# A vision tower's kernel with its 64 images written out instead of looped over

## What was changed

The loops of `images` (run by TensorE, ScalarE, GpSimd and VectorE) and of SyncE's program become loops of the Python that writes the program. All 64 images are written out on every engine, and each wait's number and each address is a constant. The order of the work is the same.

```diff
@@
         def images(eng, body):
 
 
-            body(0, 0, True, 2)
-            with eng.Fori(1, B - 3, 2) as i:
-                body(i, 1, False, 2)
-                body(i + 1, 0, False, 2)
-            for left in (2, 1, 0):
-                body(B - 1 - left, (B - 1 - left) % 2, False, left)
+            for b in range(B):
+                body(b, b % 2, b == 0, min(B - 1 - b, 2))
@@
-            full(0, 0, False)
-            with sp.Fori(1, B - 3, 2) as i:
-                full(i, 1, True)
-                full(i + 1, 0, True)
-            full(B - 3, 1, True)
+            for b in range(B - 2):
+                full(b, b % 2, b > 0)
             spread_q(B - 1, 1)
```

## What the kernel has to compute

```python
h = tok(x)                                   # 64 x 196 x 192
dots = q @ k.T * scale; se = dots.mean(heads); dots[diagonal] = -inf
keep = the top int(n * 0.75) of each row
attn = softmax(where(keep, dots, -inf) + se)
h = h + (attn @ v) @ w_out + b_out           # x of this layer: layernorm(h)
X = l2_normalize(layernorm(h)); logits = X @ l2_normalize(slots) * scale
D, C = softmax over tokens, softmax over slots
h = h + C @ (gelu((D.T @ X) @ W_down + b_down) @ W_up + b_up)
```

## Where the time went without the edit

| | us |
|---|---|
| median of 3 runs | 5102.94 |
| span of the profiled execution | 5104.9 |
| VectorE (DVE) busy | 4858.5 (95%) |
| TensorE (PE) busy | 4706.4 (92%) |
| ScalarE (ACT) busy | 3031.7 (59%) |
| GpSimd (POOL) busy | 2894.8 (57%) |
| MATCH_REPLACE8, 7296 times | 2436.9 |
| MAX8, 7296 times | 2205.1 |

### Its profile

The page is one execution under the profiler, slowest core; times in us unless marked ns, Lnnn a source line. Parts: engine busy times, 40 slices in busy tenths (PEclk is TensorE's granted clock), DMA queues, the critical chain, the costliest instruction groups (busy, mean ns, idle before and its releaser), DMA issues.

```text
span 5104.9 us, 109972 instructions
## 1 busy us (share of the span) xinstructions
PE 4706.4 (92%) x28684; PEld 3948.8 (77%) x28684; DVE 4858.5 (95%) x25009; ACT 3031.7 (59%) x8460; POOL 2894.8 (57%) x4758
## 2 busy tenths in 40 slices
PE   5899999999999999999999999999999999999995
PEld 4787887787887787787778777778777877878873
DVE  2899999999999999999999999999999999999996
ACT  2466566566566566566566566566565565665653
POOL 2555655655655655655655655555556556555553
PEclk8999999999999999999999999999999999999996
DMA  3121121111111112112112112112111211211110
GB/s 80 24 31 24 27 29 22 27 26 27 27 26 27 27 23 30 27 23 30 27 23 30 27 23 31 27 23 30 27 23 29 29 23 27 31 22 27 26 18 3
DMA packets 322794, 137.80 MB, mean 27 GB/s; under 512 B 222382, under 2 KB 321620, under 8 KB 321876
## 3 DMA queue, kind: packets, MB, share of 16 engines
q1 hardware_dynamic: 322100, 129.80, 17.5%
HBM read 81.53 MB, written 9.63 MB: 18 GB/s over the span
## 4 chain that ended last, share of the span: by engine, by line
DVE 70%; PE 14%; issue 8%; POOL 5%; ACT 2%; SPq 0%; DVEq 0%; DMA 0%; POOLq 0%; ACTq 0%
DVE sc L1206 34%; DVE m L1201 30%; PE TOKB L352 4%; DVE z L1227 3%; PE PROJ L385 1%; PE PROJ L405 1%; PE S L436 1%; PE AVB L463 1%; PE PTB L448 1%; DVE mn L1227 1%; PE S L431 1%; DVE bn L1148 1%; POOL z L1015 1%; POOL rv L1012 1%; DVE bn L1162 1%
## 5 line engine op out<-in xcount | busy, mean ns | idle before, releaser
L1206 DVE MATCH_REPLACE8 sc<-m,sc 128x196 f32<-128x196 f32 (+1 forms) x7296 | 2436.9, 337 | 0.0
L1201 DVE MAX8 m<-sc 128x8 f32<-128x196 f32 (+1 forms) x7296 | 2205.1, 341 | 123.9 <-issue 76.7
L1005 POOL TENSOR_TENSOR xs<-xs,se 128x392 f32<-128x392 f32 x576 | 586.5, 1018 | 1076.9 <-ACT xs L735 1076.9
L742 ACT ACTIVATE z<-z,mn 128x196 f32<-128x196 f32 (+1 forms) x1216 | 546.5, 455 | 410.1 <-DVE mn L1227 407.3
L352 PE MATMUL TOKB<-w_tok,x_side 128*98 128x193 f32 x3072 | 673.9, 373 | 0.0
L1012 POOL TENSOR_TENSOR rv<-rs,mone 128x2 f32<-128x2 f32 (+1 forms) x640 | 447.5, 699 | 398.1 <-ACT z L742 397.9
L352 PEld LDWEIGHTS TOKB<-w_tok,x_side 128*98 128x98 f32 x3072 | 649.5, 307 | 4.3
L1015 POOL TENSOR_SCALAR z<-z,rv 128x196 f32<-128x196 f32 (+1 forms) x1216 | 564.0, 475 | 63.6
L385 PE MATMUL PROJ<-xnT,w_qkv 96*128 96x196 f32 x3072 | 595.0, 346 | 0.8 <-ACT xnT L705 0.6
L352 PE MATMUL TOKB<-w_tok,xw 128*98 128x193 f32 x3072 | 563.1, 337 | 29.5 <-DVE w_tok L1128 20.0
L436 PE MATMUL S<-kT,qz 128*128 128x196 f32 x2304 | 570.8, 349 | 0.0
(11 more groups left out here) (164 smaller groups left out, 7855.5 us busy)
## 6 DMA issues: line engine op xcount, KB each, us to landing
xw<-in_x SPq DMA_DIRECT2D x384, 182.0 KB
qz<-qT SPq DMA_DIRECT2D x768, 48.0 KB, 2.1
out_tokens<-o SPq DMA_DIRECT2D x64, 147.0 KB
xw<-in_x SPq DMA_DIRECT2D x384, 7.0 KB
w_tok<-in_wcorner SPq DMA_DIRECT2D x1, 2304.0 KB
ql<-qT SPq DMA_DIRECT2D x128, 6.0 KB, 1.9
w_qkv<-in_wqkv SPq DMA_DIRECT2D x1, 1728.0 KB
xq<-in_wcenter SPq DMA_DIRECT2D x1, 1152.0 KB
```

The costliest lines, as they stand in the source:

```text
L742: last = A(z[i][0:rows, j, :], z[i][0:rows, j, :], ACT.Exp, bias=mn[i][0:rows, j:j + 1], scale=-1.0, accum_out=rs[i][0:rows, j:j + 1])
L1005: ins = P.tensor_tensor(t[:], t[:], m_, ALU.add)
L1201: V.max(top[0:rows, t, :], t_sc[0:rows, j, :]).then_inc(steps, 1)
L1206: V.match_replace(out=t_sc[0:rows, j, :], in_to_replace=top[0:rows, t, :], in_values=t_sc[0:rows, j, :], imm_value=-BIG).then_inc(steps, 1)
```

## A guess before measuring

VectorE was taken to bound the kernel, TensorE a close second. 5103 us less 77 us of VectorE's jumps gave 5026 us; with token waits left about as they were, the forecast was 5028 us, range 4995 to 5065.

## Measured

Change in run time: -1.5%.

The kernel with all images written out takes 5021.9 us (median of 4 runs, 5009.77 to 5048.98) against 5103.4 us: a ratio of 0.985, 95% interval 0.9816 to 0.9883. Timed a second time, in another group of runs, it took 5039.36 us against 5111.24 us, 0.9855 (0.9838 to 0.9871). The profiled execution is the slowest of the first four, 5048.98 us with a span of 5047.1 us; so its trace shows 58 us of the gain and not the 82 us of the medians.

What follows compares the result with a forecast made beforehand.

Steps and rivals of the forecast that it cites:

- the sum of 5103 - 77 us: Whole kernel: the time before less VectorE's stalls at its jumps back, 5026 us, before token waits were considered.
- VectorE's 29 jumps of 2.64 us, 76.7 us in all, lie on the path that sets the end: VectorE, first MAX8 of each iteration: 29 unnamed waits vanish, all 76.7 us counting, since VectorE has no work in hand.
- TensorE's jumps (41.4 us) go too, so its tokens come no later against VectorE's new pace: TensorE's jumps back: its 29 waits, 41.4 us, also vanish, so tokens reach a faster VectorE no later.
- The last three images as a sample of the new form: 5.14 instructions per us against 5.055: VectorE in the already written-out last images: 1.7% faster than in the loop, 79 us over the loop's 4,660 us.
- VectorE's waits for tokens stay as they are: VectorE waiting for the next image's tokens: 44.8 us left unchanged, perhaps a little less, perhaps more.
- The other side: instructions that arrive late in a program 30 times longer, 5195 us: TensorE or VectorE: late instructions stall 2.64 us in each of 64 images, costing 169 us; slower by over 0.5%: 0.04.

## Looking back

### Why the prediction was right, and where its reasons were too simple

The prediction was 5028 us, range 4995 to 5065; the kernel took 5021.9 us, and 5039.4 us when timed again. The main cause of the outcome is that the jump back to the loop's start is gone on TensorE and VectorE at once. With these two engines written out and the other three still in the loop the kernel took 5020.8 us, 1.9% less than the kernel before beside it; with VectorE alone written out 5102.3 us, 0.1% less; with all but TensorE written out 5094.8 us, 0.3% less; with all but VectorE written out 5164.7 us, 1.1% more. That it is the jumps and not the arithmetic on registers is shown by a loop of 20 images in an iteration, with 2 jumps instead of 29 and all the arithmetic still there: 5053.8 us, 52.7 us less.

That the sum of 5103 - 77 us came so near is in part luck. The profiled run gained less, 58 us, since VectorE's busy time rose; the medians gained 72 and 82 us. The slowest run of the changed kernel (5049.0 us) and two runs of the kernel before (5102.5 and 5103.2 us) have the same mean TensorE clock, 0.968: 54 us at an equal clock. The other runs of the changed kernel had a clock of 0.972 to 0.978 and were faster. The sum had a term for neither.

- *VectorE's 29 jumps of 2.64 us, 76.7 us in all, lie on the path that sets the end.* The size was right: VectorE's idle time fell by 72.8 us in the profiled run. "All of it lies on the path" held only in company. With VectorE alone freed, 51.3 of the 76.7 us came back as waits for the next image's tokens (96.1 us instead of 44.8). By the trace, the stall of 2.64 us had covered what TensorE lost at its own jump: 1.4 us, and in most iterations some microseconds at 1.2 instead of 2.4 GHz behind it.
- *TensorE's jumps (41.4 us) go too, so its tokens come no later against VectorE's new pace.* This half sentence, and not a term of the sum, carried the forecast. With TensorE alone left in its loop the wait for tokens was 93.4 us; with both freed, 50.0, 42.2 and 40.1 us in three profiled runs. The prediction gave TensorE's jumps no price of their own, and a clock that falls at them wasn't in it.
- *The last three images as a sample of the new form: 5.14 instructions per us against 5.055.* The changed kernel does 5.13 in the same two stretches. In the sample all engines are out of their loops, TensorE too, as in the changed kernel.
- *VectorE's waits for tokens stay as they are.* 50.0 instead of 44.8 us in the first profiled run, 42.2 in the second.
- *The other side: instructions that arrive late in a program 30 times longer, 5195 us.* The factor was wrong: 64 images are written out instead of six, eleven times as many. And it did not happen. Neither engine has a new wait that the profile puts down to "issue", and the instruction queues moved 6.59 MB instead of 8.01 MB. The loop of before was no smaller a reader: had its two images been fetched once and kept, six images' worth of the 6.59 MB, some 0.6 MB by estimate, would have been enough.
- *Not foreseen:* VectorE's busy time grew by 15 us, in long cases of one operation; and the first four runs spread over 39 us (5009.77 to 5048.98) where before they spread over 18. The later four spread over 11. Among the first four the times fall as TensorE's mean clock rises: 5048.98 us at 0.968, 5026.3 and 5017.49 at 0.975, 5009.77 at 0.978.

What a jump costs is a fetch of instructions, as far as the Trainium skill goes: "Runtime: NRT & Kernel Launch", section "Instruction fetch mechanics", says that a taken branch to a place outside the two pages held on the engine stalls until the page there has been fetched. The traces agree: the price of each jump is fixed, 2.64 us with two images in the body and 2.7 us with twenty, and the loop fetches instructions that it throws away, 8.01 MB for 109,972 executed, 73 bytes each, where the written-out program moves 6.59 MB for 103,003, 64 bytes each. That the engine waits for the fetch during the jump isn't shown by them. "Advanced Engine Details and Errata", section "Control Flow Timing", gives some 51 ns for an unconditional and 108 ns for a conditional branch; the jump here is some 24 times the dearer of the two on VectorE, 2.64 us, and takes 1.4 us on TensorE, and the measured numbers decide.

### What to carry to other kernels

A loop's jump back cost microseconds here, not nanoseconds, on an engine with no work in hand; count the iterations times the "issue" wait at the top of the body, and either write the images out or put many in an iteration (20 in place of 2 brought 52.7 us here, the full writing-out 72 to 82). But where two engines are nearly level, take the stall from both: from VectorE alone it brought 0.1%, from TensorE and the rest without VectorE it cost 1.1%. Before a saving is booked, ask what the engine meets next, whether the engine behind it has got faster by as much, and whether a wait that grows will cost TensorE its clock.

### What the runs showed of the hardware that was not expected

- Freeing every engine but the busiest one made the kernel slower, 5164.7 us instead of 5106.5. TensorE, which feeds VectorE, got to its attention product early and waited 2.22 us instead of 0.93 in the iteration shown; its clock was granted 0.50 and then 0.55 over the next 14 us. The clock fell at this place in 28 of 29 iterations and in none before, and TensorE's busy time over the run rose by 57.5 us.
- TensorE's own jump of 1.4 us can cost its clock too. With VectorE alone written out it did in 20 of 29 iterations, and then 12 matmuls took 4.15 instead of 2.19 us in the two iterations shown.
- The price of a jump differs between engines, 2.64 us on VectorE and 1.43 us (41.4 us in 29 times) on TensorE. With a body ten times as long it was 2.7 and 1.5 us.
- The kernel in a loop of two images read more instruction bytes, 8.01 MB, than the one without a loop, 6.59 MB.
